# Layer 3's routing weights spread by TensorE, the norms' inverse roots on GpSimd, and a re-planned order

## The chip, the cores and the metric

One Trainium2 chip. One program runs on all 8 cores at once; four cores share each of the two batch rows, and no core talks to another. The metric is the device time in microseconds of the slowest core. Die 0 is cores 0 to 3, die 1 cores 4 to 7.

## The reference, cut to what matters

The input is 2 rows of 1024 tokens of 128 numbers. A first block (layernorm, attention of 16 heads with a cluster term, an MLP) is followed by a network of four layers, which has most of the work:

```python
x = hidden_states                     # (2, 1024, 128)
for l in range(4):
    res = x
    h = _rms(x, ln1_w[l])             # x * rsqrt(mean(x*x) + 1e-5) * w
    h = _attention(h, ...)            # causal, 16 heads of 64, 4 key heads
    x = jnp.clip(res + h, -100.0, 100.0)
    res = x
    h = _rms(x, ln2_w[l])
    # _moe: probs = softmax(h @ wr); the best 2 of 8 experts, normed to sum 1 -> comb
    for e in range(8):
        hh = jax.nn.silu(h @ wg[e]) * (h @ wu[e])
        out = out + comb[..., e:e + 1] * (hh @ wd[e])
    x = jnp.clip(res + out, -100.0, 100.0)
return x
```

The result is layernormed and added to the network's input. All arithmetic is float32 in effect: projections and scores run as products of high and low halves.

## The kernel before, in words

Each core computes layers 0 to 2 for all 1024 tokens of its row and layer 3 only for the 256 tokens it owns. The 1024 tokens are two halves of 512; attention runs over 8 "heads" n (4 key groups in each half), and a layer's second half overlaps the experts of the first half and the next layer's projections.

All five engines have one hand-built program order. It comes from a planner, `network_order()`: every piece of work is a stage with an engine, a name, a cost and what it needs, and `scheduled()` lays the stages out by their longest chain to the end plus a table of offsets for each kind (`NETWORK_LEAD`), with a window of choice for each engine (`NETWORK_SLACK`). Each engine then issues its list strictly in that order; semaphore waits stand ahead of each instruction. The names that matter here:

- A network norm q is `Nc` (clip, VectorE), `Ns` (square, ScalarE), `Nv` (sum, VectorE, L2837), `Nd` (logarithm and exponential, ScalarE, L1951 and L1953: a first inverse root y), `Nw` (mean square, VectorE, L2844), `Ni` (one Newton step on y in `refine`, three VectorE instructions, L2707, L2709, L2711, on 4 or 2 columns), `Nm` (scaling, ScalarE, L1959), `T` (transposes, TensorE, L2133), `Nh` and `Nl` (high and low half, ScalarE and VectorE). There are 15 of them.
- Routing: `G` (logits, TensorE), `Ga`, `Gr`, `Gb` (ranks and weights, VectorE), `Gt` (transpose, TensorE, L2519), `Gc` (copy to `wrow`, 8 x 512, ScalarE, L2050), `Gd` (`wrow` to DRAM, L1608), and for each expert `B` (one row of it from DRAM to all 128 partitions of `spread`, L1617, three buffers). `Gd` and `B` are issued by the sync engine's queue, in order with the loads of the experts' weights.
- An expert unit n (half an expert): `Ug` and `Uu` (gate and up products, three matmuls each, L2304 to L2306), `Si` (silu into `gate`, L2063), `Hw` (gate times up, left in the up product's PSUM bank, L2900), `Hf` (times `spread`, into `gate`, L2905), `Y` (down product, L2472). The bank is free after `Hf`.
- Attention: `S` on TensorE (scores, L2393 and L2394), `S` on ScalarE (exponential, L1991), `S` on GpSimd (running sum of the probabilities, `xw`, L1742), `V` (L2416), `D` (denominator, L2431, then L2698 and L2701), `O` (L2442 and L2868). Maxima: `M` (L2362, L2752, L2749), `X` (the two halves of a split maximum joined, L2759), `J` (turned, L2374).
- GpSimd also has `A` (L1760), `L` (L1766 and L1769) and `El` (low halves of expert weights, L1776), all in one order with its `S`.

In layer 3, unlike layers 0 to 2, nothing of a next layer overlaps the experts: when the last attention tile is done, one norm, one routing, 16 units of 256 columns and the closing layernorm follow.

## Time and profile before

| | |
|---|---|
| median of 3 runs | 1492.29 us (1491.82 to 1492.93) |
| the profiled execution | 1494.72 us, span of its slowest core (7) 1492.9 us |
| spans of the 8 cores in it | 1474.9 to 1492.9 us |
| busy: TensorE, VectorE, ScalarE, GpSimd | 1364.1, 1063.0, 833.3, 795.5 us |

The span runs from a core's first instruction to its last; 1.8 us of the execution lie around it. Core 7 is the one shown. Busy shares are means over stages that differ, so the stages are read one at a time. "PEclk" is the TensorE clock that was granted, as a share of full speed.

### The profile page before, as it was taken

What the parts mean: (1) busy time and instruction counts of PE and PEld (TensorE: products, weight loads), DVE (VectorE), ACT (ScalarE), POOL (GpSimd) and SP (SyncE); (2) the same over time, 40 slices, a digit from 0 to 9 for tenths busy, and PEclk for the clock granted to TensorE, in tenths of its full rate; (3) what the DMA queues carried; (4) which work ended last, traced back from release to release, by engine and by line L of the source; (5) the groups of instructions that cost most, each with busy time, mean ns of one, the idle gap of its engine ahead of it and who ended that gap; (6) DMA issues with size and microseconds to landing.
All of it is one profiled execution on the core that took longest, in us unless ns stands there. A gap on an engine that the chain in (4) does not pass through costs nothing. (4 is left out here: it accounts for less than half of the span.)

```text
span 1492.9 us, 34978 instructions; the slowest of 8 cores (1474.9 to 1492.9 us)
## 1 busy us (share of the span) xinstructions
PE 1364.1 (91%) x13427; PEld 956.1 (64%) x13427; DVE 1063.0 (71%) x1961; ACT 833.3 (56%) x1583; POOL 795.5 (53%) x660
## 2 busy tenths in 40 slices
PE   5899999987999999989999999899999999797866
PEld 3455455455767777766767777666677777565545
DVE  6777777568887867696877767687987654565634
ACT  5278666756555555655545556555555554354443
POOL 3334000055676597853675697842778984143531
PEclk9799999998999999999999999999999999697877
DMA  4456203053524421443424322352423213253202
GB/s 111 69 116 134 45 2 68 20 115 94 135 59 111 108 51 33 112 105 108 101 59 124 94 52 60 85 140 61 99 56 83 63 48 100 71 135 73 56 2 64
DMA packets 99860, 120.26 MB, mean 81 GB/s; under 512 B 25080, under 2 KB 67648, under 8 KB 99696
## 3 DMA queue, kind: packets, MB, share of 16 engines
q1 hardware_dynamic: 99440, 117.97, 33.7%
q8 instruction: 108, 1.77, 0.5%
q14 instruction: 56, 0.46, 0.1%
q10 hardware_dynamic: 256, 0.07, 0.0%
HBM read 47.70 MB, written 2.33 MB: 34 GB/s over the span
## 5 line engine op out<-in xcount | busy, mean ns | idle before, releaser
L1991 ACT ACTIVATE prob<-psA 128x512 f32<-128x512 f32 x480 | 269.3, 583 | 234.0 <-PE psA L2394 172.9
L1742 POOL TENSOR_TENSOR xw<-xw,prob 128x512 f32<-128x512 f32 (+3 forms) x284 | 356.2, 1254 | 50.8 <-ACT prob L1991 21.0
L2416 PE MATMUL psA<-prob,vv 128*32 128x128 f32 (+2 forms) x7680 | 250.2, 273 | 3.9 <-DVE inner L2868 1.5
L2416 PEld LDWEIGHTS psA<-prob,vv 128*32 128x32 f32 x7680 | 198.0, 110 | 52.0 <-issue 38.5
L2393 PE MATMUL psA<-qs,ks 128*128 128x512 f32 x480 | 217.1, 452 | 13.6 <-DMA qs<-mrow 9.1
L1742 POOL TENSOR_TENSOR xw<-prob 128x512 f32<-128x512 f32 x92 | 118.0, 1283 | 174.8 <-ACT prob L1991 147.3
L2362 PE MATMUL psA<-ks,qs 128*128 128x512 f32 (+3 forms) x624 | 195.1, 392 | 13.8 <-DVE mxp L2752 2.8
L2394 PE MATMUL psA<-qs,ks 128*128 128x512 f32 x480 | 192.7, 401 | 0.0
L2752 DVE TENSOR_REDUCE mxp<-psA 128x1 f32<-128x512 f32 (+2 forms) x244 | 155.1, 684 | 45.7 <-PE psA L2362 45.1
L2645 DVE TENSOR_REDUCE mxp<-psA 128x1 f32<-128x1024 f32 x128 | 151.7, 1220 | 48.1 <-PE psA L2203 46.0
L1889 ACT ACTIVATE pr<-psA 128x512 f32<-128x512 f32 x256 | 134.2, 605 | 48.6 <-PE psA L2233 26.5
L2698 DVE RECIPROCAL rden<-psA 128x128 f32<-128x128 f32 x104 | 99.2, 953 | 86.2 <-PE psA L2431 84.7
L2362 PEld LDWEIGHTS psA<-ks,qs 128*128 128x128 f32 x624 | 110.9, 196 | 68.3 <-DVE mxp L2752 17.4
L1760 POOL TENSOR_TENSOR rab<-rab,rbp 128x512 f32<-128x512 f32 (+1 forms) x88 | 107.5, 1233 | 82.3 <-DMA rbp<-rab 82.3
L2749 DVE CUSTOM_DVE_ANT_0 psA<-psA,maskq 128x512 f32<-128x512 f32 (+1 forms) x224 | 136.9, 657 | 15.9 <-PE psA L2362 15.5
L1776 POOL TENSOR_TENSOR el<-est,eh 128x512 fp32r<-128x512 f32 x56 | 71.9, 1284 | 128.3 <-ACT eh L2056 128.2
L2393 PEld LDWEIGHTS psA<-qs,ks 128*128 128x128 f32 x480 | 93.4, 195 | 68.1 <-issue 22.9
L2063 ACT ACTIVATE gate<-psA 128x512 f32<-128x512 f32 (+1 forms) x112 | 63.1, 567 | 101.0 <-PE psA L2306 63.9
L2304 PE MATMUL psA<-xh,eh 128*128 128x512 f32 (+1 forms) x224 | 110.8, 495 | 9.1 <-DVE gate L2905 4.7
L2900 DVE TENSOR_TENSOR psA<-gate,psA 128x512 f32<-128x512 f32 (+1 forms) x112 | 73.2, 657 | 59.8 <-ACT gate L2063 37.1
L2472 PE MATMUL psA<-gate,ed 128*128 128x512 f32 (+1 forms) x224 | 105.0, 567 | 0.0
L2394 PEld LDWEIGHTS psA<-qs,ks 128*128 128x128 f32 x480 | 94.4, 197 | 10.8 <-issue 2.1
(226 smaller groups left out, 2407.5 us busy)
## 6 DMA issues: line engine op xcount, KB each, us to landing
qs<-qt SPq DMA_DIRECT2D x96, 256.0 KB, 4.6
rbp<-rab SPq DMA_DIRECT2D x96, 192.0 KB, 3.6
spread<-routing_weights SPq DMA_DIRECT2D x48, 256.0 KB, 3.7
est<-in_L_ffn_wg SPq DMA_DIRECT2D x56, 128.0 KB, 2.4
est<-in_L_ffn_wu SPq DMA_DIRECT2D x56, 128.0 KB, 2.8
ed<-in_L_ffn_wd SPq DMA_DIRECT2D x56, 128.0 KB, 3.0
qs<-qs SPq DMA_DIRECT2D x24, 256.0 KB, 4.8
rbp<-rab SPq DMA_DIRECT2D x32, 128.0 KB, 2.3
```

The lines of the kernel that those rows point to most:

```text
L1742: g.tensor_tensor(by_head(total, seen), by_head(before, seen), by_head(prob[:, x % PLACES, :], seen), ALU.add).then_inc(s_su, 1)
L1760: g.tensor_tensor(ra[:, w, 0:m], ra[:, w, 0:m], rbp[:, w, 0:m], ALU.add).then_inc(s_ad, 1)
L1889: act(pr1[:, at % 2, h, :], psS1[:, x % 3, :], ACT.Exp).then_inc(s_ex1, 1)
L1991: act(by_head(prob[:, x % PLACES, :], seen), by_head(psS[:, x % 2, :], seen), ACT.Exp, scale=float(HD) ** -0.5).then_inc(s_ex, 1)
L2304: mm(dst, high[:, w0:w1], xhs, start=start, stop=False, skip_group_check=True)
L2362: ins = mm(bank[:, i, :], stack(qs1[j], l)[:, h + i, t * P:(t + 1) * P], ks[g][:, 0, k0:k1], start=(i == 0 and seed is None), stop=not mas ...
L2393: mm(bank, ks[g][:, 0, tile], stack(qs1[j], l)[:, :, qs], start=not masked, stop=False, skip_group_check=True)
L2394: mm(bank, ks[g][:, 1, tile], stack(qs2[j], l)[:, :, qs], start=False, stop=True, skip_group_check=True).then_inc(s_qk, 1)
L2416: ins = mm(psO[T % 2][h * QD:(h + 1) * QD, e * P + seen:(e + 1) * P], vv[:, kt, v0:v0 + QD], prob[:, x % PLACES, h * P + seen:(h + 1) * P] ...
L2645: vec.tensor_reduce(mxp1[:, o % 2, h * TPC + t:h * TPC + t + 1], pair("M", o, t, h), AX.X, ALU.max).then_inc(s_mx1, 1)
L2749: vec.tensor_tensor_reduce(out=bank[:, 0, :], in0=bank[:, 0, :], in1=maskq[k][:, CH - (k1 - k0):CH], scale=1.0, scalar=LOWEST, op0=ALU.add ...
L2752: vec.tensor_reduce(dst, bank, AX.X, ALU.max).then_inc(s_mr, 1)
```

## The change

Four edits.

1. **Layer 3's routing weights.** `Gd` and `B` are gone for layer 3. New stages `Sp` (p = 0 to 3, two experts each) make the spread on TensorE: for each expert a 128 x 256 product of a column of the identity, repeated 128 times, with `wrow` (8 x 256), into one of the two output banks `psO`. `Hf` reads that bank. `Hw` of layer 3 writes into `gate` instead of into the PSUM bank, so the bank is free after `Hw`.
2. **The norms' roots.** `Nw` and `Ni` of all 15 network norms move from VectorE to GpSimd; the Newton step has four instructions there in place of three, each waiting on the one before. The closing layernorm stays on VectorE.
3. **Joined maxima.** `X` is one `tensor_reduce` over both halves in place of a `tensor_tensor` of two inputs.
4. **Order.** Waits ahead of several instructions change places, two waits that others imply are dropped for masked scores, and the tables `NETWORK_LEAD`, `NETWORK_SLACK` and `NETWORK_TURNING` have new values, which changes the order of stages on every engine. The planner's price of `J`'s transfer goes from 2400 to 2900 ns.

```diff
-PORT = ("K", "Wb", "R", "Zb", "X", "Nb", "Zr", "Nc")
-NETWORK_SLACK = {"tensor": 203, "scalar": 160, "vector": 144, "gpsimd": 44, "sync": 154945}
+PORT = ("K", "Wb", "R", "Zb", "Nb", "Zr", "Nc")
+NETWORK_SLACK = {"tensor": 205, "scalar": 81, "vector": 177, "gpsimd": 205, "sync": 8484141}
...
-NETWORK_TURNING = 3280
+NETWORK_TURNING = 4767
...
-        stage("vector", ("Nw", q), 100, ("vector", ("Nv", q)))
-        stage("vector", ("Ni", q), 480, ("scalar", ("Nd", q)), ("vector", ("Nw", q)))
-        stage("scalar", ("Nm", q), 1150 * part, ("vector", ("Ni", q)))
+        stage("gpsimd", ("Nw", q), 100, ("vector", ("Nv", q)))
+        stage("gpsimd", ("Ni", q), 650, ("scalar", ("Nd", q)), ("gpsimd", ("Nw", q)))
+        stage("scalar", ("Nm", q), 1150 * part, ("gpsimd", ("Ni", q)))
...
-        if f == 0:
+        spread_by = ("land", ("B", w))
+        if l == L - 1:
+            p = e // 2
+            spread_by = ("tensor", ("Sp", p))
+            if n % 4 == 0:
+                stage("tensor", ("Sp", p), 2 * 10 + 853, ("scalar", ("Gc", g)), ("vector", ("Hf", n - 5)) if p > 1 else ("vector", ("O", L - 1, LAST[1] - p, 0)))
+        elif f == 0:
...
+                    last = kt + 1 == key_tiles(kind_of(l), n, t)
+                    if kt > 1 and not last:
+                        g_.wait_ge(s_su, summed(l, n, t, kt) - 1)
                     g_.wait_ge(s_ex, x + 5)
-                    if kt > 1:
+                    if kt > 1 and last:
                         g_.wait_ge(s_su, summed(l, n, t, kt) - 1)
...
+                elif what == "Nw":
+                    q = i[0]
+                    _, _, _, n, t0 = network_norm(q)
+                    g_.wait_ge(s_nr, q + 1)
+                    if q > 1:
+                        g_.wait_ge(s_ni, N_RISE * (norm_before(q) + 1))
+                    g.tensor_scalar(msq[:, t0:t0 + n], vsum[:, t0:t0 + n], -0.5 / D, -0.5e-5, ALU.mult, ALU.add).then_inc(s_nw, 1)
+                elif what == "Ni":
...
+                    g_.wait_ge(s_nd, 2 * (q + 1))
+                    g_.wait_ge(s_nw, q + 1)
+                    g.tensor_tensor(r, y, y, ALU.mult).then_inc(s_ni, 1)
+                    g_.wait_ge(s_ni, N_RISE * q + 1)
+                    g.tensor_tensor(r, r, m, ALU.mult).then_inc(s_ni, 1)
+                    g_.wait_ge(s_ni, N_RISE * q + 2)
+                    g.tensor_scalar(r, r, 1.5, None, ALU.add).then_inc(s_ni, 1)
+                    g_.wait_ge(s_ni, N_RISE * q + 3)
+                    g.tensor_tensor(r, r, y, ALU.mult).then_inc(s_ni, 1)
...
+                elif what == "Sp":
+                    p, m, g = i[0], width(L - 1), HALVES * (L - 1)
+                    if p < 2:
+                        t_.wait_ge(s_cth, g + 1)
+                        t_.wait_ge(s_wx, tile_at(L - 1, LAST[1] - p, 0) + 3)
+                    else:
+                        t_.wait_ge(s_hf, UNITS * (L - 1) + 4 * (p - 1))
+                    for k in range(2):
+                        ins = mm(psO[p % 2][:, k * m:(k + 1) * m], ident[0:E, 2 * p + k:2 * p + k + 1].broadcast_to([E, P]), wrow[0:E, 0:m], start=True, stop=True)
+                    ins.then_inc(s_sp, 1)
...
-                vec.tensor_tensor(mxq[:, u % 2, 0:m], mxp[:, 0, 0:m], mxp[:, 1, 0:m], ALU.max).then_inc(s_mr, 1)
+                vec.tensor_reduce(mxq[:, u % 2, 0:m], mxp[:, :, 0:m].rearrange("p a n -> p n a"), AX.X, ALU.max).then_inc(s_mr, 1)
...
-                    vec.tensor_tensor(bank, gate_of(n), bank, ALU.mult).then_inc(s_hw, 1)
+                    vec.tensor_tensor(gate_of(n) if n // UNITS == L - 1 else bank, gate_of(n), bank, ALU.mult).then_inc(s_hw, 1)
...
+                    if n // UNITS == L - 1:
+                        p, m = n // 4 % (E // 2), width(L - 1)
+                        v.wait_ge(s_sp, p + 1)
+                        vec.tensor_tensor(gate_of(n), gate_of(n), psO[p % 2][:, n // 2 % 2 * m:(n // 2 % 2 + 1) * m], ALU.mult).then_inc(s_hf, 1)
+                        continue
```

The other reordered waits are of the same kind: on TensorE in `P`, `W`, `G`, `Ug` and `S`, on ScalarE in `H` and `Si`, on VectorE in `M` and `O`, the wait that is expected to end last is put last. Where a bank's release depended on `Hf` of a layer-3 unit, it now depends on `Hw`.

## Rows read from the trace of the kernel before

**Rows 1.** The profile's page: busy us, share of the span, instructions.
```profile
PE 1364.1 (91%) x13427; PEld 956.1 (64%) x13427; DVE 1063.0 (71%) x1961; ACT 833.3 (56%) x1583; POOL 795.5 (53%) x660
```

**Rows 2.** Windows, core 7: busy PE, PEld, DVE, ACT, POOL; clock, DMA, GB/s.
```profile
420.00:1260.00 840.00, 808.79 (x9445) 599.04 (x9445) 623.74 (x1221) 463.83 (x855) 573.69 (x452) 0.99 0.34 84
1260.00:1492.90 232.90, 182.26 (x1597) 131.57 (x1595) 125.73 (x285) 101.96 (x213) 84.55 (x83) 0.81 0.27 66
840.00:870.00 30.00, 29.79 (x484) 23.57 (x488) 19.91 (x41) 19.47 (x37) 28.29 (x23) 1.00 0.27 69
1459.00:1466.00 7.00, 2.08 (x9) 1.46 (x7) 1.44 (x4) 1.90 (x6) 1.27 (x1) 0.50 0.26 91
1466.00:1471.00 5.00, 5.00 (x20) 4.70 (x21) 2.88 (x8) 2.03 (x4) 2.01 (x2) 0.52 0.31 85
1471.00:1484.50 13.50, 13.49 (x89) 12.14 (x87) 8.12 (x20) 4.95 (x12) 3.10 (x3) 1.00 0.32 89
```

**Rows 3.** Timeline of the end, core 7: layer 3's norm, routing and first experts.
```profile
1450.77 0.16 DVE L2707 TENSOR_TENSOR rstd<-std 128x2 f32<-128x2 f32 x1 [0.40 <-ACT std L1953]
...
1451.35 0.70 ACT L1959 ACTIVATE normed<-inner_own,rstd 128x128 f32<-128x128 f32 x2 [0.62 <-DVE rstd L2711]
...
1459.37 0.38 ACT L2050 ACTIVATE wrow<-psA 8x256 f32<-8x256 f32 x1
...
1465.42 1.09 DVE L2905 TENSOR_TENSOR gate<-psA,spread 128x256 f32<-128x256 f32 x3 [4.08 <-DMA spread<-routing_weights]
...
1465.90 0.58 PE L2304 MATMUL psA<-xh,eh 128*128 128x256 f32 x1 [4.45 <-DVE gate L2905]
...
1482.53 1.96 PE L2472 MATMUL psA<-gate,ed 128*128 128x256 f32 x8
```

**Rows 4.** Timeline, core 7: a norm of layer 0; the last row, transposes of a later norm.
```profile
439.88 0.84 DVE L2707 TENSOR_TENSOR rstd<-std 128x4 f32<-128x4 f32 x1 [0.56 <-ACT std L1953]
...
442.01 1.19 DVE L2711 SCALAR_TENSOR_TENSOR rstd<-rstd,std 128x4 f32<-128x4 f32 x1
...
443.23 1.29 ACT L1959 ACTIVATE normed<-inner,rstd 128x128 f32<-128x128 f32 x4 [2.38 <-DVE rstd L2711]
...
444.57 0.66 PE L2133 MATMUL psA<-ident,normed 128*128 128x128 f32 x4 [2.08 <-ACT normed L1959]
...
1033.52 0.66 PE L2133 MATMUL psA<-ident,normed 128*128 128x128 f32 x4 [1.06 <-ACT normed L1959]
```

**Rows 5.** Timeline of GpSimd in the same norm.
```profile
439.43 1.28 POOL L1742 TENSOR_TENSOR xw<-xw,prob 128x512 f32<-128x512 f32 x1
...
441.92 1.26 POOL L1742 TENSOR_TENSOR xw<-xw,prob 128x512 f32<-128x512 f32 x1
```

**Rows 6.** Lines by themselves: smallest, median and largest ns of one, first and last start.
```profile
L2759 DVE TENSOR_TENSOR mxq<-mxp x16: 165/569/998, 425.2 to 1431.1; 128x16 f32<-128x16 f32 x12, 128x4 f32<-128x4 f32 x4
...
L2787 DVE TENSOR_REDUCE psA<-psA x7: 200/233/233, 448.2 to 1455.0; 128x32 f32<-128x64 f32 x6, 128x16 f32<-128x32 f32 x1
```

**Rows 7.** Groups of GpSimd by shape: count, busy us and mean ns, idle before.
```profile
L1742 POOL TENSOR_TENSOR xw<-xw,prob 128x512 f32<-128x512 f32 x264 | 342.3, 1296 | 48.2 <-ACT prob L1991 20.3 <-POOL xw L1742 0.4
...
L1742 POOL TENSOR_TENSOR xw<-xw,prob 128x128 f32<-128x128 f32 x8 | 3.6, 454 | 1.1 <-ACT prob L1991 0.2
```

**Rows 8.** Timeline of GpSimd in layer 3's last head.
```profile
1437.22 1.28 POOL L1742 TENSOR_TENSOR xw<-prob 128x512 f32<-128x512 f32 x1 [4.82 <-ACT prob L1991]
1438.64 6.72 POOL L1742 TENSOR_TENSOR xw<-xw,prob 128x512 f32<-128x512 f32 x6
```

**Rows 9.** Who waited, whole span: the joined maxima's turn, and the denominators.
```profile
  DVE mxq L2759: 3.1, 10
...
  POOL xw L1742: 18.5, 17
```

**Rows 10.** Spans and mean clock of the fastest and the slowest core.
```profile
core 5: 1474.9 us, clock 0.967
...
core 7: 1492.9 us, clock 0.949
```

More of the change, by code:

```diff
@@ L735, in readers @@
         return [("scalar", ("Nh", *i)), ("vector", ("Nl", *i))]
+    if what == "Uu" and unit(i[0])[0] == L - 1:
+        return [("vector", ("Hw", *i))]
     engine, name = {"P": ("vector", "P"), "W": ("scalar", "W"), "M": ("vector", "M"), "J": ("scalar", "J"), "G": ("vector", "Gb"), "Gt": ("scalar", "Gc"),
@@ L855, in turn_maximum @@
         stage("sync", item, 560, ("scalar", item))
-        stage("land", item, 2400, ("sync", item))
+        stage("land", item, 2900, ("sync", item))
     def released(x):
@@ L951, in expert_unit @@
         stage("vector", ("Hw", n), 68 + 536 * part, ("scalar", ("Si", n)), ("tensor", ("Uu", n)))
-        stage("vector", ("Hf", n), 68 + 536 * part, ("vector", ("Hw", n)), ("land", ("B", w)))
+        stage("vector", ("Hf", n), 68 + 536 * part, ("vector", ("Hw", n)), spread_by)
         stage("tensor", ("Y", n), 10 + 853 * part, ("vector", ("Hf", n)))
@@ L1330, in emptied @@
             if what == "Uu":
-                return [(s_hf, i[0] + 1)]
+                return [(s_hw if unit(i[0])[0] == L - 1 else s_hf, i[0] + 1)]
             if what == "Y":
@@ L2071, in _ @@
                     a.wait_ge(s_za, 2)
-                    act(nz2, nz, ACT.Square).then_inc(s_zs, 1)
+                    act(nz2, nz, ACT.Square).then_inc(s_zd, 1)
                 elif what == "Zd":
@@ L2310, in project @@
                 g, b, dst = GROUP[n], ROW[n], bank_of("P", l, n, w)
+                if w or n not in FIRST:
+                    vacant("P", l, n, w)
+                t_.wait_ge(s_nl, NORM_AT[l, 0, b] + 1)
+                if w == 0 and n in FIRST:
+                    vacant("P", l, n, w)
                 if l:
@@ L2384, in scores2 @@
                         t_.wait_ge(s_zero, zeroed(g))
-                if x == 0:
-                    t_.wait_ge(s_ex1, N_EX1)
-                if unit_before_step(x) is not None:
-                    t_.wait_ge(s_si, unit_before_step(x) + 1)
-                t_.wait_ge(s_ex, x + 3)
                 masked = on_diagonal(k, n, t, kt)
@@ L2392, in scores2 @@
                     t_.wait_ge(s_sz, l * len(MASKED[0]) + MASKED[k][n, t, kt] + 1)
+                else:
+                    t_.wait_ge(s_ex, x + 3)
+                    if unit_before_step(x) is not None:
+                        t_.wait_ge(s_si, unit_before_step(x) + 1)
                 mm(bank, ks[g][:, 0, tile], stack(qs1[j], l)[:, :, qs], start=not masked, stop=False, skip_group_check=True)
@@ L2837, in _ @@
                     vec.tensor_reduce(vsum[:, t0:t0 + n], norm_space(q), AX.X, ALU.add).then_inc(s_nr, 1)
-                elif what == "Nw":
-                    q = i[0]
-                    _, _, _, n, t0 = network_norm(q)
-                    v.wait_ge(s_nr, q + 1)
-                    if q > 1:
-                        v.wait_ge(s_ni, N_ROOT * (norm_before(q) + 1))
-                    vec.tensor_scalar(msq[:, t0:t0 + n], vsum[:, t0:t0 + n], 1.0 / D, 1e-5, ALU.mult, ALU.add).then_inc(s_nw, 1)
-                elif what == "Ni":
-                    q = i[0]
-                    _, _, _, n, t0 = network_norm(q)
-                    v.wait_ge(s_nd, 2 * (q + 1))
-                    v.wait_ge(s_nw, q + 1)
-                    refine(slice(t0, t0 + n), s_ni, N_ROOT * q)
                 elif what == "Nl":
```

60 lines of the change are left out of this document (32 added, 28 removed), and 32 rows, old and new, of tables (FIXED, NETWORK_LEAD).

## The prediction, made before the change was run

> **What bounds the kernel now.** I read the page first, for where TensorE has gaps: it is busy 91% of the span [rows 1], and the page's slices have it near full except in the first block and in the last sixth. The windows give the two regimes on core 7. From 420 to 1260 us TensorE is busy 808.8 of 840 us at a clock of 0.99: 31.2 us idle, scattered over the changes from one layer to the next. From 1260 us to the end it is busy 182.3 of 232.9 us, 50.6 us idle, at a clock of 0.81 [rows 2]. So in the middle a change gains only what TensorE waits for or does less of; in layer 3, where nothing overlaps the chains, each step of a chain counts, and an idle stretch is followed by matmuls at the lower of the two clock levels (1.2 and 2.4 GHz): from 1459 to 1466 the granted clock is 0.50 with TensorE idle 4.9 of 7 us, it stays near 0.52 for the next 5 us of unbroken work, and is 1.00 after that [rows 2]. Then I read the end in order of time, one norm in the middle with GpSimd beside it, and last the small instructions by themselves.
>
> **Edit 1, the spread.** Before, `wrow` is ready at 1459.75, the weights are in SBUF at 1465.42, and TensorE, whose up products have no free bank until `Hf` has run, stands still 4.45 us of that time [rows 3]. After it, TensorE is without a gap to about 1484.5 [rows 2, 3]. The new path is `wrow`, then two fp32 products of 256 columns. `Y` is such a product too: 8 of its records take 1.96 us at full clock, two records for a product, so 0.44 us each (0.5 with the last one's end) [rows 3]; at half clock 0.88. `Sp` is two of them: 0.88 or 1.76 us. Eight products add 3.5 us of TensorE at full clock, none of it there before. After 1465.90 the old kernel ran 25 groups of three matmuls and 16 `Y` (counted in the timeline; the windows' 20 and 89 records agree with 25 x 3 + 16 x 2 = 107): 18.6 us, of which at full clock 25 x 0.36 + 16 x 0.44 = 16.0 and 2.6 for the time at half clock. From 1459.8 on the new one has 27 groups (two of them ran before the stall), 16 `Y` and four `Sp`: 27 x 0.36 + 7.0 + 3.5 = 20.2 us at full clock, and if the clock again takes some 5 us of work to rise, 2.5 us more. It ends near 1482.5 in place of 1484.5: **-2.0 us**. The eight spreads and one store also leave the sync queue, where they stood ahead of weight loads behind waits on `Hf`; the loads come earlier, which I cost at nothing, as TensorE did not wait for weights there. Ends: the weights of the last experts become the wait instead (0), or all runs at full clock (-4.5, as 24.7 us of work and stall become 20.2). What is late next is TensorE itself. The second `Sp` pair needs `Hf` of the first, so it can't run ahead; it sits between units that are in any case ready.
>
> **Edit 2, the roots.** In the middle, the first and the last of three VectorE instructions on four columns take 0.84 and 1.19 us [rows 4], and each ends when the 1.3 us instruction that GpSimd is running ends (440.72 against 440.71, 443.20 against 443.18) [rows 5]. With GpSimd idle the same instruction takes 0.16 us [rows 3]. So the Newton step waits for GpSimd by a lock that both need, and from the first of them to the scaling 3.35 us pass (439.88 to 443.23) [rows 4]. Ten norms lie in layers 0 to 2 with attention beside them like this one, the shortest with one of the three instructions at 0.16 and the longest with none; in layer 3's norm, where nobody competes, ScalarE waits 0.62 us for all three [rows 3]. On GpSimd: from 1296 ns for 512 columns and 454 for 128 the slope is 2.2 ns a column, leaving about 0.18 us for one of 4 columns [rows 7]. Where an instruction waits on the one before it, starts are 1.42 us apart for 1.28 of work (1437.22 to 1438.64) [rows 8], a gap of 0.14. Four steps: 4 x 0.32 = 1.3 us. GpSimd must first end what it is running, 0 to 1.28 us, 0.5 taken as a mean (GpSimd is busy 574 of 840 us, half of 1.28 times 0.68 is 0.44) [rows 2]. So 1.8 us in place of 3.35.
> TensorE's idle time just before the transposes is 2.08 us in the norm shown, and so it is at the same place of layer 1; at the other half change it is 1.06 us, again in two layers [rows 4]. The other six show none. I take 1.6 + 1.6 + 0.5 + 0.5 = **-4.2 us**, between nothing (the next wait is as late) and the whole 6.3. Where nobody competes the step gets longer, 0.6 to 1.3 us, and three such norms are on the path: the first of the network, the pair after layer 2's last attention, and layer 3's last one, 3 x 0.7 = **+2.1 us** (bounds: 0.8, from 0.9 us for four steps without a gap, and 4.8, from 2.2 us, if each step costs the 0.55 of a short instruction). What is queued behind: `Ni` waits for ScalarE, and GpSimd's sums, `A`, `L` and `El` stand behind it; the 15 norms add about 15 x 5 x 0.3 = 23 us of GpSimd to 795 [rows 1].
> The Trainium skill ("SBUF — State Buffer", section "Who interferes with whom") has the pair of ports as an exclusive lock for whole instructions, taken by whoever comes first, also against GpSimd. Each of the four new steps could then stand behind a VectorE instruction with two SBUF inputs; by that rule the moved norm would not be free of the lock but would pay it on the other side. No row of before shows a GpSimd instruction of 4 columns, and what that would cost is the first rival's price.
>
> **Edit 3, the join.** `tensor_tensor` of 16 columns takes 165 to 998 ns, median 569; a `tensor_reduce` of such a size 200 to 233 ns [rows 6]. That is 0.35 us x 16 of VectorE, but TensorE waited for it only 3.1 us in ten cases [rows 9]: **-1 us**, between 0 and -3.
>
> **Edit 4, the waits.** None of them is shown as an instruction. The nearest row is the gap of 0.14 us between dependent GpSimd instructions [rows 8], in which one or two waits are handled. Putting the wait that ends last at the end of the list can save a part of that; for GpSimd's sums that are not a tile's last, the own result is now waited for first, and where GpSimd is the slow one that may add as much. TensorE waited 18.5 us for such sums [rows 9]. I take 0, between -3 and +2.
>
> **Edit 4, the order.** It moves stages on every engine and queue: experts' loads, projections and maxima against attention. No row shows the new order. What it can gain is bounded by TensorE's idle time, 31 us in the middle and 51 in layer 3 [rows 2]; what it can lose is of the same kind. How strongly small shifts act is seen between cores that run the same program: 1474.9 and 1492.9 us, with mean clocks of 0.967 and 0.949 [rows 10]. I take -1.5 us, as layer 3's idle leaves more to gain than to lose, between -15 and +12.
>
> **The sum.** -2.0 - 4.2 + 2.1 - 1 + 0 - 1.5 = -6.6 us. On the profiled execution, 1494.7 becomes 1488.1; its time is 2.4 above the median, so 1492.3 - 6.6 = 1485.7 us for a median of runs.
>
> **The rivals.** *GpSimd becomes the one that is waited for (slower).* It is in order: while `Ni` waits for ScalarE's two instructions (0.55 us) and runs its four steps, sums of the attention stand still, up to 0.6 + 1.3 us a norm, and up to 0.7 us more for each step that the lock holds up. For: from 840 to 870 us GpSimd is busy 28.3 of 30 us beside a TensorE at 29.8 [rows 2], and TensorE already waited 18.5 us for sums [rows 9]. Against: the norms lie at half changes, where GpSimd has more room. It decides once a norm's stretch leaves GpSimd less than about 2 us of free time; then ten norms cost 1.9 each plus 0.3 of lock, +22 us less the 4 that were lateness anyway, of which TensorE has gaps for half: +9, and with the other terms (-2.0 + 2.1 - 1 - 1.5) some +7: 1499 us.
> *The order gains much.* If it closes a quarter of layer 3's 51 us of idle time, and part of the half clock goes with it, -10 to -12: 1476 us. For: clock 0.81 over 233 us [rows 2] means that gaps cost twice. Against: layer 3's chains (last sum, denominator, reciprocal, output) are fixed.
> *The terms hold and the order gives them back, or the stalls only move.* Each norm's gain is TensorE's only if nothing else is as late; if the VectorE parts of other chains come last instead, only edit 1 and 3 remain against +2.1: 1491 to 1493 us, no change.
> *The order loses in layer 3.* A gap of 3 us at two places with the clock after it at half for 5 us: +8 to +10 against -5: 1497 us.
>
> **How the numbers follow.** Forecast, 1480 to 1489.2: 0.38. Order gains much, under 1480: 0.22. No change: 0.18. GpSimd as the new wait: 0.12. Order loses: 0.10. A measurement of this kernel tells 0.2%, 3.0 us, from no change: faster (under 1489.3) 0.60, same 0.18, slower (over 1495.3) 0.22. The range of 8 in 10 runs from 1473, halfway into the second case, to 1499, the price of the GpSimd rival. The forecast's own range is 1480 to 1489.
>
> **What would show it.** Edit 1: `Hf` of the first unit starts 2 to 4 us after `wrow` in place of 5.7, and TensorE has no gap of over 2 us there; the stretch from `wrow` to the last `Y` falls from 24.7 to about 22.7 us. Edit 2: exponential to scaling at 1.3 us with GpSimd free and about 1.8 with it busy; no GpSimd step of 4 columns over 0.3 us. If such steps show 0.5 us or more, the lock holds on this side too. Edit 3: L2759's successor at about 0.2 us each time. The order: idle time of TensorE after 1260 us, 50.6 before. I am wrong if that idle time grows by more than 5 us, or if TensorE's wait for sums goes well over 18.5 us.

## The result, and the profile after

| | before | after |
|---|---|---|
| median | 1492.41 us (4 runs, 1491.82 to 1492.93) | 1465.82 us (4 runs, 1463.85 to 1466.12) |
| profiled execution; spans of the 8 cores | 1494.72 us; 1474.9 to 1492.9 us | 1463.85 us; 1455.5 to 1462.0 us |

The ratio is 0.9819, with an interval of 0.9802 to 0.9836: 27 us faster. The prediction was 1485.7 us with a range of 1473 to 1499, so the direction was as forecast, the size four times too small, and the result lies outside the range.

The profile's page after, of core 1, to be set beside [rows 1]: busy us, share, instructions.

```profile
PE 1347.8 (92%) x13443; PEld 949.1 (65%) x13443; DVE 1035.1 (71%) x1901; ACT 826.5 (57%) x1583; POOL 811.1 (55%) x735
```

GpSimd has 75 more instructions (15 norms x 5) and 15.6 us more work; VectorE has 27.9 us less. To find the place I cut every core's run at three marks: the start of the first clip of the network, the last pair of clips ahead of layer 3, and the start of the very last clip (the 7 us of the closing layernorm behind it are in no part). Means over the 8 cores: head 433.5 us before and 437.4 after, **middle 833.3 and 807.8**, layer 3 210.4 and 206.4. So 25.5 us come out of the middle, 4.0 out of layer 3, and the head gives 3.9 back. How far two executions differ by themselves is seen between after and e3 below, which are the same up to layer 3: heads of 437.4 and 439.7 us, middles of 807.8 and 807.9.

The same middle on core 7 in the windows (columns as in [rows 2]), before:

```profile
436.50:1272.10 835.60, 803.62 (x9424) 595.71 (x9423) 613.53 (x1199) 462.45 (x852) 574.33 (x451) 0.99 0.33 83
```

and after, then two windows of its last experts:

```profile
436.70:1244.30 807.60, 794.57 (x9428) 592.16 (x9420) 586.33 (x1161) 459.65 (x855) 585.17 (x498) 1.00 0.36 87
...
1430.00:1437.00 7.00, 6.78 (x39) 5.88 (x40) 4.00 (x11) 2.83 (x9) 2.50 (x2) 1.00 0.30 85
1437.00:1442.00 5.00, 5.00 (x40) 4.78 (x38) 2.87 (x8) 2.97 (x8) 2.58 (x2) 1.00 0.39 119
```

On core 7 TensorE's idle time in the middle falls from 32.0 to 13.0 us, and its busy time by 9.0 for the same number of matmuls within four; the means of the 8 cores are 32.5 to 12.9 us idle and 5.9 us less busy. In the windows of the last experts the granted clock is 1.00, where [rows 2] had 0.50 and 0.52 for 12 us.

What TensorE's matmuls waited for in the middle, core 7, largest first (sum in us, times, longest), before:

```profile
PE psA L2393 <- DMA qs<-mrow: 8.2, 6, 2.3
PE psA L2133 <- ACT normed L1959: 5.2, 3, 2.1
PE psA L2304 <- DVE mxq L2749: 3.8, 2, 1.9
```

and after:

```profile
PE psA L2470 <- POOL xw L1757: 2.6, 6, 0.6
...
PE psA L2401 <- DVE mxq L2802: 1.6, 2, 0.8
PE psA L2169 <- ACT normed L1995: 1.6, 6, 0.4
...
PE psA L2432 <- DMA qs<-mrow: 0.6, 1, 0.6
```

The first row before is the scores' wait for the transfer of the turned maxima (`J`), the second the transposes' wait for the norm's scaling, and all rows with `mxq` and `mxp` are waits for VectorE's maxima: together 8.5 us before, 2.5 after.

The end in order of time after, core 7, to be set beside [rows 3]:

```profile
1430.33 0.36 ACT L2086 ACTIVATE wrow<-psA 8x256 f32<-8x256 f32 x1
...
1431.95 1.99 PE L2575 MATMUL psA<-wrow,ident 8*128 8x256 f32 x8
...
1433.18 2.08 DVE L2944 TENSOR_TENSOR gate<-gate,psA 128x256 f32<-128x256 f32 x6 [0.63 <-PE psA L2575]
...
1433.87 1.99 PE L2511 MATMUL psA<-gate,ed 128*128 128x256 f32 x8
```

From `wrow` ready (1430.69) to the first `Hf` it is 2.5 us, 5.7 before. The two first spread pairs, 8 records, take 1.99 us, as 8 records of `Y` do.

The norm of layer 0, core 7, to be set beside [rows 4] and [rows 5]:

```profile
439.41 0.20 ACT L1989 ACTIVATE std<-std 128x4 f32<-128x4 f32 x1
440.21 0.19 POOL L1764 TENSOR_SCALAR msq<-vsum 128x4 f32<-128x4 f32 x1
440.55 0.20 POOL L1772 TENSOR_TENSOR rstd<-std 128x4 f32<-128x4 f32 x1
440.83 0.20 POOL L1774 TENSOR_TENSOR rstd<-rstd,msq 128x4 f32<-128x4 f32 x1
441.12 0.22 POOL L1776 TENSOR_SCALAR rstd<-rstd 128x4 f32<-128x4 f32 x1
441.42 0.20 POOL L1778 TENSOR_TENSOR rstd<-rstd,std 128x4 f32<-128x4 f32 x1
...
441.65 1.28 ACT L1995 ACTIVATE normed<-inner,rstd 128x128 f32<-128x128 f32 x4 [1.03 <-POOL rstd L1778]
...
442.99 0.66 PE L2169 MATMUL psA<-ident,normed 128*128 128x128 f32 x4 [0.21 <-ACT normed L1995]
```

From the end of the exponential to the scaling it is 2.04 us, of which the chain of four steps is 1.10; 3.38 us before. I call this the root stretch. There are eight norms that start between 440 and 1035 us; their root stretches on core 7 add up to **26.4 us before** (2.4 to 4.1 each) and **13.7 after** (1.2 to 2.1). This sum is given for each experiment.

The small instructions by themselves after, the root's first and last step and the join of the maxima [rows 6]: smallest, median and largest ns.

```profile
L1772 POOL TENSOR_TENSOR rstd<-std x15: 193/198/325, 280.7 to 1419.8; 128x4 f32<-128x4 f32 x14, 128x2 f32<-128x2 f32 x1
...
L1778 POOL TENSOR_TENSOR rstd<-rstd,std x15: 194/199/201, 281.6 to 1420.6; 128x4 f32<-128x4 f32 x14, 128x2 f32<-128x2 f32 x1
...
L2809 DVE TENSOR_REDUCE mxq<-mxp x16: 161/184/191, 426.8 to 1399.5; 128x16 f32<-128x32 f32 x12, 128x4 f32<-128x8 f32 x4
```

Who waited, whole span, core 7: before, the scaling for the root and the transposes for the scaling, then the same after (sum in us, times, longest).

```profile
ACT normed L1959 <- DVE rstd L2711: 20.8, 12, 3.0
...
PE psA L2133 <- ACT normed L1959: 14.1, 6, 4.7
```

```profile
PE psA L2169 <- ACT normed L1995: 12.1, 10, 5.1
ACT normed L1995 <- POOL rstd L1778: 8.9, 13, 1.2
```

ScalarE's wait for the roots fell by 11.9 us, TensorE's for the scaling by only 2.0. Read like that, the roots would hardly matter. The experiments say otherwise.

One wait grew: TensorE's for GpSimd's sums, over the whole span, which was 18.5 us in 17 cases [rows 9]:

```profile
POOL xw L1757: 25.3, 35
```

The 0.325 us of the root's longest first step is one norm's, near 365 us, and it is there on every core (0.318 to 0.326 us). On core 7:

```profile
364.26 0.69 DVE L2915 TENSOR_TENSOR ks<-rab,ks 64x512 fp32r<-64x512 f32 x1
...
364.68 0.33 POOL L1772 TENSOR_TENSOR rstd<-std 128x4 f32<-128x4 f32 x1 [0.37 <-ACT std L1989]
```

VectorE is in the middle of an instruction with two inputs in SBUF, and GpSimd's step ends 0.06 us after it, on all 8 cores. No other root step of core 7 started under such an instruction of VectorE, and none took more than 0.24 us.

### The profile page after: what moved, and what is told of

Same layout as the page of the kernel before. It is cut to its first block, busy times and chain, and to the rows that moved or that the text cites. A ratio compares the mean times of both kernels' runs of the same rounds, so it can differ in the third digit from the quotient of the medians.

```text
span 1462.0 us, 34894 instructions; the slowest of 8 cores (1455.5 to 1462.0 us)
## 1 busy us (share of the span) xinstructions
PE 1347.8 (92%) x13443; PEld 949.1 (65%) x13443; DVE 1035.1 (71%) x1901; ACT 826.5 (57%) x1583; POOL 811.1 (55%) x735
## 4 chain that ended last, share of the span: by engine, by line
PE 58%; POOL 14%; DVE 11%; issue 7%; ACT 6%; DMA 2%; SPq 1%; POOLq 0%; DVEq 0%; ACTq 0%
POOL xw L1757 10%; PE psA L2455 7%; PE psA L2401 5%; PE psA L2432 5%; PE psA L2258 4%; PE psA L2511 4%; PE psA L2433 4%; PE psA L2239 4%; PE psA L2340 4%; PE psA L2269 4%; PE psA L2341 3%; PE psA L2342 3%; PE psA L2481 2%; DVE mxp L2802 2%; POOL rab L1796 2%
## 5 line engine op out<-in xcount | busy, mean ns | idle before, releaser
L2027 ACT ACTIVATE prob<-psA 128x512 f32<-128x512 f32 x480 | 265.2, 584 | 232.8 <-PE psA L2433 180.1
L2455 PE MATMUL psA<-prob,vv 128*32 128x128 f32 (+2 forms) x7680 | 244.2, 273 | 3.1 <-ACT prob L2027 0.9
L2455 PEld LDWEIGHTS psA<-prob,vv 128*32 128x32 f32 x7680 | 201.2, 110 | 38.0 <-issue 27.7
L2432 PE MATMUL psA<-qs,ks 128*128 128x512 f32 x480 | 211.7, 442 | 5.4 <-ACT psA L2048 2.5
L2433 PE MATMUL psA<-qs,ks 128*128 128x512 f32 x480 | 189.0, 395 | 0.0
L2432 PEld LDWEIGHTS psA<-qs,ks 128*128 128x128 f32 x480 | 92.1, 192 | 50.1 <-ACT prob L2027 17.7
L2433 PEld LDWEIGHTS psA<-qs,ks 128*128 128x128 f32 x480 | 92.7, 193 | 9.7 <-issue 1.4
L2937 DVE TENSOR_TENSOR psA<-gate,psA 128x512 f32<-128x512 f32 x96 | 66.3, 696 | 41.9 <-ACT gate L2099 34.2
```

What stands on the lines that cost most here:

```text
L2027: act(by_head(prob[:, x % PLACES, :], seen), by_head(psS[:, x % 2, :], seen), ACT.Exp, scale=float(HD) ** -0.5).then_inc(s_ex, 1)
L2432: mm(bank, ks[g][:, 0, tile], stack(qs1[j], l)[:, :, qs], start=not masked, stop=False, skip_group_check=True)
L2433: mm(bank, ks[g][:, 1, tile], stack(qs2[j], l)[:, :, qs], start=False, stop=True, skip_group_check=True).then_inc(s_qk, 1)
L2455: ins = mm(psO[T % 2][h * QD:(h + 1) * QD, e * P + seen:(e + 1) * P], vv[:, kt, v0:v0 + QD], prob[:, x % PLACES, h * P + seen:(h + 1) * P] ...
```

## The experiments

The theory: the norms' chain sets the pace in the middle even where TensorE shows no idle time at the transposes, and the shorter roots are the largest term. The rivals: the new order is, or the shorter VectorE work and the waits are. All of these kernels compute the whole reference. Differences in us are differences of ratios times 1492.4, each to some 2 to 4.5 us either way, so a difference under some 4 us isn't told apart from nothing by the times alone; there the parts of the run and the rows of waits carry what is said. "Idle" is TensorE's idle time in the middle, mean of the 8 cores.

| run | ratio (interval) | against after | head / middle / layer 3 | idle | root stretches |
|---|---|---|---|---|---|
| before | 1 | +27 | 433.5 / 833.3 / 210.4 | 32.5 | 26.4 |
| after | 0.9819 (0.9802-0.9836) |  | 437.4 / 807.8 / 206.4 | 12.9 | 13.7 |
| e1 | 0.9913 (0.9886-0.9940) | +14 | 433.5 / 821.8 / 209.2 | 26.0 | 20.2 |
| e2 | 0.9980 (0.9967-0.9993) | +24 | 440.5 / 828.8 / 208.6 | 28.2 | 21.1 |
| e3 | 0.9839 (0.9824-0.9853) | +3.0 | 439.7 / 807.9 / 210.1 | 13.1 | 13.8 |
| e4 | 0.9938 (0.9921-0.9955) | +17.8 | 440.9 / 823.9 / 207.0 | 25.7 | 23.3 |
| e5 | 0.9957 (0.9934-0.9980) | +21 | 434.9 / 827.1 / 212.8 | 30.0 | 20.3 |
| e6 | 0.9868 (0.9848-0.9887) | +7.3 | 440.2 / 813.5 / 210.0 | 17.3 | 13.6 |
| e7 | 0.9848 (0.9828-0.9867) | +4.3 | 438.5 / 811.6 / 206.3 | 15.4 | 13.7 |
| e8 | 0.9981 (0.9964-0.9997) | +24.2 | 438.0 / 825.7 / 213.5 | 26.4 | 25.9 |
| e9 | 0.9801 (0.9781-0.9820) | -2.7 | 438.7 / 806.8 / 207.0 | 12.4 | 13.0 |
| e10 | 0.9817 (0.9800-0.9834) | 0 | 437.9 / 809.5 / 207.2 | 14.7 | 13.6 |
| e11 | 0.9848 (0.9831-0.9865) | +4.3 | 440.1 / 810.8 / 208.4 | 15.9 | 13.9 |
| e12 | 0.9926 (0.9907-0.9945) | +16 | 432.5 / 824.8 / 213.1 | 20.9 | 22.8 |
| e13 | 1.0137 (1.0107-1.0167) | +47 | 434.0 / 848.0 / 216.9 | 40.2 | 32.5 |
| e14 | 0.9843 (0.9816-0.9870) | +3.6 | 438.2 / 810.7 / 207.7 | 15.8 | 13.7 |
| e15 | 0.9822 (0.9793-0.9851) | 0 | 439.1 / 807.1 / 208.3 | 12.4 | 13.7 |
| e16 | 0.9880 (0.9853-0.9907) | +9 | 440.1 / 816.6 / 206.4 | 15.6 | 12.3 |
| e17 | 0.9902 (0.9874-0.9931) | +12.4 | 438.9 / 819.3 / 208.5 | 19.1 | 13.7 |

**e1 and e2: order and code apart.** e1 keeps before's order and DRAM spread and takes the roots, the join and the waits; the two root stages are put into GpSimd's list where the plan has them in time. e2 takes after's order with `Sp`, and puts roots, join and waits back.

```diff
 # e1, on before
+    NETWORK[a].remove(name)
+    NETWORK[b].insert(next((i for i, other in enumerate(NETWORK[b]) if STAMP[b, other] > at), len(NETWORK[b])), name)
+for q in range(NORMS):
+    for what in ("Nw", "Ni"):
+        move((what, q), "vector", "gpsimd")
```

> The order of before with the roots on GpSimd (each placed by its planned start), the join as one reduction and the waits of after; layer 3's weights still go through DRAM. By the theory that the new order closed TensorE's idle time in the middle, this is only -3 to -6 us against before (the blind terms for roots, join and waits) and TensorE's idle time from the first half-layer's clip to layer 3 stays near 30 us of 32. By the rival that the small steps did it (roots off the lock, join, waits), it is -15 to -25 us with that idle time under 12.

> The order of after with roots on VectorE, the join as tensor_tensor and the waits of before; layer 3's spread on TensorE stays. By the order theory it keeps 15 us or more of the 26.6 (below 1477 us). By the rival of the small steps it gives back 15 to 25 of them (1481 to 1491 us).

Measured: e1 is 13 us faster than before, e2 only 3.0. The code alone is worth about half, the order alone almost nothing, and 13 + 3 is short of 27: they need each other. Each alone leaves most of the idle time, 26.0 and 28.2 us. The wait for the transfer of the turned maxima, 8.2 us on core 7 before, goes with the order: it is 7.2 to 10.3 us (means of the 8 cores) in the four kernels with before's lists (before, e1, e5, e13) and at most 1.4 in all the others. e2, with the roots on VectorE, has waits for VectorE's maxima in its place.

**e3: the spread back, on after.** `Gd` and `B` of layer 3 again, `Sp` gone.

```diff
-                stage("tensor", ("Sp", p), 2 * 10 + 853, ...)
...
-    if what == "Uu" and unit(i[0])[0] == L - 1:
-        return [("vector", ("Hw", *i))]
```

> After, with layer 3's routing weights through DRAM again; all engines have the same order up to layer 3's last experts. The blind price of this edit alone is 2.0 us: 1467.8 us, Hf of the first unit some 5.7 us after wrow in place of 2 to 4. If the end's gain is mostly this edit it costs 3 us or more; if weights or the clock hide it, under 1 us.

Measured +3.0 us, which by the times alone is within noise, layer 3 +3.7, the middle unchanged (+0.1). Its end in order of time, core 7:

```profile
1433.12 0.36 ACT L2076 ACTIVATE wrow<-psA 8x256 f32<-8x256 f32 x1
...
1438.41 1.09 DVE L2921 TENSOR_TENSOR gate<-psA,spread 128x256 f32<-128x256 f32 x3 [3.33 <-DMA spread<-routing_weights]
...
1438.89 0.58 PE L2330 MATMUL psA<-xh,eh 128*128 128x256 f32 x1 [3.71 <-DVE gate L2921]
```

The stall of [rows 3] is back: 4.9 us from `wrow` ready to `Hf`, TensorE idle 3.7 us, its first matmul after it 0.58 us. From `wrow` ready (1433.48) to the start of the last clip (1459.16) it is 25.7 us, in after 21.0.

**e4 and e5: the roots alone, from both sides.** e4 puts them back on VectorE on after; e5 moves only them to GpSimd on before.

```diff
 # e4, on after
+        move((what, q), "gpsimd", "vector")
...
+                    refine(slice(t0, t0 + n), s_ni, N_ROOT * q)
```

> After, with only the norms' roots back on VectorE, at their planned places. The blind price is 2.1 us of gain (4.2 less 2.1), so 1468 us. By the rival of the small steps the norms are where the middle's idle time went, and this gives back 10 us or more; the three instructions then take up to 1.2 us each again.

> Before, in its own order, with only the norms' roots on GpSimd. The blind price was -2.1 us (0.9986). If the roots' true worth is what taking them back from after showed (some 18 us) and does not need the new order, it is -10 us or more (under 0.993). If the old order can't use the freed time, -3 to -8 us.

Measured: e4 +17.8 us, the middle +16.1 with 9.6 us more of root stretches; e5 6.4 us faster than before, the middle -6.2 with 6.1 us less. In e4 TensorE's wait for the scaling over the whole span is 12.2 us, in after 12.1. The time that the roots cost doesn't stand in that row. It stands in the middle's rows of the maxima; core 7 of e4:

```profile
PE psA L2397 <- DVE mxq L2795: 4.9, 2, 2.5
PE psA L2165 <- ACT normed L1991: 2.9, 2, 1.5
PE psA L2397 <- DVE mxp L2795: 2.9, 1, 2.9
...
PE psA L2165 <- DVE mxp L2795: 2.5, 2, 1.3
```

With two smaller rows, TensorE waits 14.1 us for VectorE's maxima there, 2.5 in after; at the transposes it is 1.3 us more than after. VectorE's list is in order, and the maxima are what stands behind the roots in it. e5 shows the same from the other side: its waits for the maxima are all but gone (8.5 us before), while the wait at the transposes is 6.0 us, 5.2 before:

```profile
PE psA L2172 <- ACT normed L1998: 6.0, 6, 1.3
```

The trace of before shows how. In the norm at 636 us the root's three steps wait at the lock, a maximum stands right behind them in VectorE's list, and TensorE waits for it with a projection of the next layer; the root's last step and TensorE's matmul:

```profile
638.21 1.18 DVE L2711 SCALAR_TENSOR_TENSOR rstd<-rstd,std 128x4 f32<-128x4 f32 x1
...
640.20 0.47 PE L2304 MATMUL psA<-xh,wah 128*128 128x512 f32 x1 [1.93 <-DVE mxq L2749]
```

Four such places, each with a maximum right behind a root, make 6.7 of before's 8.5 us. So what the roots give here, they give through VectorE's list, and not at the transposes. In e5 a part of it is lost again: the scores' waits for the transfer (10.3 us on core 7) and for exponentials (3.9, 0.7 before) are longer. Neither list was planned for the roots where e4 and e5 put them, which is part of both prices.

**e8 and e13: the chain made longer.** Five more dependent multiplications by 1.0 on GpSimd's root, on after (e8) and on e5 (e13). Results and the other engines' work stay as they are.

```diff
-        N_ROOT, N_RISE = 3, 4
+        N_ROOT, N_RISE = 3, 9
...
+                    for i in range(4, N_RISE):
+                        g_.wait_ge(s_ni, N_RISE * q + i)
+                        g.tensor_scalar(r, r, 1.0, None, ALU.mult).then_inc(s_ni, 1)
```

> After, with five more dependent GpSimd steps in each root (times 1.0), some 1.5 us more of chain for each of 15 norms, and nothing on VectorE. Theory A (VectorE's occupied time): under 6 us over after, mostly the three norms at layer 3 and the opening (3 x 1.5). Theory B (chain length): 12 us or more over after.

> The kernel before in its own order with the roots on GpSimd and five more dependent steps in each root (1.5 us of chain). In the new order those steps cost 18 us in the middle stretch (from the first half's clip to layer 3), over 1:1. If the norms' chain is on the path in the old order too, this is +12 us or more in the same stretch against the roots alone (827 us becomes 839); if the old order has slack around its norms, +3 to +8, which would say why the same edit gives -6 us there and -16 in the new order.

Measured: e8 +24.2 us. Its norm of layer 0, core 7:

```profile
442.06 1.44 POOL L1781 TENSOR_SCALAR rstd<-rstd 128x4 f32<-128x4 f32 x5
...
443.53 1.28 ACT L1998 ACTIVATE normed<-inner,rstd 128x128 f32<-128x128 f32 x4 [2.58 <-POOL rstd L1781]
```

Each norm grows by 1.5 us, and the eight norms together by 12.2. (A ninth lies in the middle, at 1077 us in after, but its scaling stands 82 us behind its exponential in after and in e8, so nothing waits for its root.) The middle grows by 17.9 us: 13.5 of idle time and 4.4 of busy time. Core 7 of e8, then of e13, whose middle grows by 20.9 us over e5, 10.2 idle and 10.6 busy:

```profile
PE psA L2172 <- ACT normed L1998: 13.5, 8, 1.9
PE psA L2473 <- POOL xw L1757: 4.1, 7, 1.3
...
437.00:1262.00 825.00, 798.68 (x9432) 596.39 (x9420) 585.94 (x1161) 460.35 (x855) 595.24 (x543) 0.99 0.35 85
```

```profile
PE psA L2175 <- ACT normed L2001: 15.1, 6, 2.8
...
433.70:1282.10 848.40, 808.54 (x9424) 602.21 (x9423) 585.72 (x1163) 461.90 (x852) 592.93 (x542) 0.98 0.34 82
```

The added length comes out where the prediction looked for it: at the transposes TensorE waits 13.5 us in e8, 1.6 in after, and 15.1 in e13, 6.0 in e5. The longer root also holds up the sums behind it in GpSimd's list, a second way in which it could have cost, but that wait is 4.1 us against 2.6. The busy time goes with the clock: granted 0.99 in e8 against 1.00 in after, and 0.98 in e13 against 1.00 in e5. So the norms' chain has almost no slack in either order; made longer, it costs about its length in idle time and, with the lower clock, 1.5 times its length in e8 and 1.5 to 1.7 in e13 (with and without the ninth norm, whose scaling follows its root in that order). That doesn't say what a shorter chain gives: e5 and e9 ask that.

**e9: the chain made shorter.** Five instructions, but only two dependent ones after the first three.

```diff
-                    g.tensor_tensor(r, r, m, ALU.mult).then_inc(s_ni, 1)
+                    g.tensor_tensor(a, y, m, ALU.mult).then_inc(s_ni, 1)
+                    g.tensor_scalar(c, y, 1.5, None, ALU.mult).then_inc(s_ni, 1)
```

> After, with the Newton step on GpSimd as five instructions of which only two wait for an earlier one (y*y, y*m, 1.5*y side by side, then a product and a sum), in place of four that each wait. If a start costs 0.2 us without and 0.3 with a wait, the chain goes from 1.2 to some 1.1 to 1.2 us, so within 3 us of after. If the gap between dependent ones is larger than that, -3 to -6 us against after.

Measured -2.7 us, root stretches 13.0: the right sign, but not told apart from after. On core 7 the wait at the transposes is 0.6 us in place of 1.6. It is the fastest version seen, 1463.97 us.

**e12, e16, e18: the tables.** e12 is after's stages with before's `NETWORK_LEAD`, `NETWORK_SLACK` and `NETWORK_TURNING`. e16 is e9 with before's `"Row"` entries only. e18 sets back one price.

```diff
 # e18
-        stage("land", item, 2900, ("sync", item))
+        stage("land", item, 2400, ("sync", item))
```

> After's stages and code, planned with the offsets, the windows and the turning price of before. By the order theory of the first batch the tables alone are worth 3 us (1469). If tables and stages only work together (tables found for these stage costs), it gives back 8 us or more.

> After with the wider Newton step, and in the planner's table the entries of the first block's last part (Row) as before, all others new. After reaches its first clip 4 us later than before does and the old tables reach it 5 us earlier than after. If that is the Row entries' doing and the middle doesn't depend on them, this is 4 to 6 us faster than after (1460 us). If the tables only work whole, the middle loses more than that and it is slower than after.

> After, with the planner's price for the maxima's transfer at 2400 ns again in place of 2900, and all else new. Nothing of the code changes but the order that the planner makes. If tables and prices only work together, as the old tables under new stages (+16 us) and the mixed tables (+10 us) suggest, it is 5 us or more over after; if the price is a small thing, within 3 us.

Measured: e12 +16 us, e16 +9 (12 behind e9, its nearest). Its root stretches are 22.8 though the roots are on GpSimd. Norm of layer 0, core 7:

```profile
433.97 0.20 ACT L1988 ACTIVATE std<-std 128x4 f32<-128x4 f32 x1
434.00 1.29 POOL L1756 TENSOR_TENSOR xw<-xw,prob 128x512 f32<-128x512 f32 x1
435.25 1.28 POOL L1795 TENSOR_TENSOR rab<-rab,rbp 128x512 f32<-128x512 f32 x1
436.48 0.20 POOL L1771 TENSOR_TENSOR rstd<-std 128x4 f32<-128x4 f32 x1
...
437.58 1.28 ACT L1994 ACTIVATE normed<-inner,rstd 128x128 f32<-128x128 f32 x4 [0.61 <-POOL rstd L1777]
```

The root's input is there at 434.17, but GpSimd's list has a sum and an `A` ahead of it, and it starts at 436.48. In after it is the `Nw` at 440.21 that follows the last sum directly. So with the new tables the roots stand at the right place in GpSimd's order, 9 us of root stretches; e1 and e5, in before's order, have long stretches as well (20.2 and 20.3). But TensorE's wait at the transposes is 1.6 us in e12 as in after; its idle time is longer at other places (attention's outputs and probabilities), so what the stretches are worth in the 16 us isn't shown. e16, with root stretches of 12.3, is 9.8 us longer in the middle than e9, though only the entries for the first block's last part differ, and the head didn't come back to 433 (440.1): this part of the table can't be changed back alone. e18, from one number, has profiled spans of 1494.4 to 1505.8 us; its fastest run was 1504.61 us against 1490.28 for before's, and there is no ratio for it. Its root stretches are short (14.0), its middle is 834.6, layer 3 216.6. So a plan for the same instructions can cost 40 us, which was no case of mine.

**e6, e10, e11, e15: the waits.** e6 puts all of them back, e10 those of TensorE, e11 that of GpSimd, e15 those of ScalarE and VectorE.

```diff
 # e11, on after
-                    if kt > 1 and not last:
-                        g_.wait_ge(s_su, summed(l, n, t, kt) - 1)
                     g_.wait_ge(s_ex, x + 5)
-                    if kt > 1 and last:
+                    if kt > 1:
```

> After, with all waits in the old places. The blind price was 0 (-3 to +2). What the three runs so far leave over: -13 us for roots, join and waits together in the old order. If the waits have a part in it, this gives back 3 us or more; by the blind term it is within 3 us of after (1463 to 1469).

> After, with only TensorE's waits in the old places (projections, values, scores, routing, gate products). All waits back cost 7 us. If they were TensorE's, this gives 5 us or more over after; if they were those of the other engines, under 2.

> After, with only the waits of GpSimd's sums in the old order (exponential first, own result last, for all of them). If the new order of these two is worth much, 3 us or more over after; my blind text held that it could cost as much as it saves, then it is within 2 us, or faster than after.

> After, with the waits of ScalarE and VectorE in the old places. All waits cost 7 us, GpSimd's alone 4, TensorE's alone 0: what is left, some 3 us, should be here; under 1 us would say that the parts don't add up.

Measured: e6 +7.3, e11 +4.3, e10 and e15 nothing. The reordering of GpSimd's one wait is the part that shows: in the middle TensorE waits 5.7 us for sums on core 7 of e11, 2.6 in after, and the middle is 3.0 us longer. The two others had no effect alone, and the parts don't add up to e6. GpSimd's sums, core 7, first in after, then in e11:

```profile
511.84 5.43 POOL L1757 TENSOR_TENSOR xw<-xw,prob 128x512 f32<-128x512 f32 x4
```

```profile
516.05 5.56 POOL L1754 TENSOR_TENSOR xw<-xw,prob 128x512 f32<-128x512 f32 x4
```

Less the last one's 1.29 us, a start every 1.38 us in place of 1.42. That is 0.04 us each, against the sign I had feared; over the 200 or so such sums of core 7 that follow one another the median is 1.37 us in after, 1.43 in e11.

**e14: the join back, on after.**

```diff
-                vec.tensor_reduce(mxq[:, u % 2, 0:m], mxp[:, :, 0:m].rearrange("p a n -> p n a"), AX.X, ALU.max).then_inc(s_mr, 1)
+                vec.tensor_tensor(mxq[:, u % 2, 0:m], mxp[:, 0, 0:m], mxp[:, 1, 0:m], ALU.max).then_inc(s_mr, 1)
```

> After, with the joined maxima as tensor_tensor again. The blind price was 1 us (0 to 3), so 1465 to 1469 us. If a join behind GpSimd's lock holds a whole head's path (maxima, turn, transfer), it costs more than its own 6 us of VectorE time and gives 6 us or more.

Measured +3.6 us, the middle +2.9, of which TensorE's wait for the join itself is 2.6 on core 7, none in after. The group in e14 (count, busy us and mean ns, idle before), where in after the 16 joins take 2.9 us, 180 ns in the mean:

```profile
L2809 DVE TENSOR_TENSOR mxq<-mxp 128x16 f32<-128x16 f32 (+1 forms) x16 | 9.0, 565 | 0.4
```

**e7 and e17: VectorE as busy as before.** Beside GpSimd's roots, VectorE also does the four old instructions of 13 norms into a buffer that nobody reads, at the roots' planned time (e7, where VectorE also has to wait for ScalarE's exponential) or 5 us later (e17).

```diff
 # e17, on e7
-        at = STAMP["gpsimd", (what, q)]
+        at = STAMP["gpsimd", (what, q)] + 5000
```

> After, with the roots on GpSimd as they are, and for 13 of the 15 norms VectorE also runs the four small instructions at the planned places of the roots, into a scratch tile that nobody reads. The chain stays short; only VectorE's time and the waiting at the lock come back. Theory A (VectorE's occupied time and what queues behind it is what the roots cost): 10 us or more over after, near the 1483 of the roots back. Theory B (the length of the norm's chain is what cost): under 4 us over after.

> As the kernel in which VectorE runs the four small instructions beside the roots on GpSimd, but these stand 5 us later in VectorE's planned order, where GpSimd is at its sums again, so that they do wait at the lock (at their first place they took 0.16 to 0.5 us). The norm's chain is untouched. If VectorE's time at the lock is itself worth much, 8 us or more over after; if it is the chain that counts, under 5 us, little more than the 5 of the first place.

Measured: e7 +4.3, e17 +12.4 us, root stretches 13.7 in both. The unused instructions in e17, core 7, which compete there with GpSimd's sums, in groups by shape (one of the four kinds; the others take 559, 422 and 412 ns):

```profile
L2911 DVE SCALAR_TENSOR_TENSOR spare<-std,msq 128x4 f32<-128x4 f32 x12 | 5.1, 425 | 0.0
```

In e7 the two last kinds take 159 and 152 ns: planned at the same time as GpSimd's small root steps, they hardly meet its sums, and e7 said less than I had hoped. In e17 they take 0.42 us, so there they do. The 16.9 us of them that lie in the middle cost 11.5 us there, 6.2 of it idle time, with the root stretches unchanged: VectorE's own time is on the path as well, at about two thirds of its length. The first theory, the chain alone, was too narrow.

## Why the prediction was wrong

**Edit 1: the mechanism was right, the size too small.** The wait for DRAM went, and `Hf` comes 2.5 us after `wrow`, in the 2 to 4 given. e3 prices it at 3.0 us (3.7 in layer 3), for -2.0 and bounds of 0 and -4.5. The stretch from `wrow` to the last `Y`, for which 22.7 us were given, is 19.6 on every core, where it was 22.7 to 24.8 before, 24.0 in the mean. What I had allowed for and didn't come is the half clock: it was 1.00 from 1430 us on (windows of after), and by itself that was to make -4.5 of the -2.0.

**Edit 2 failed, and not in its length.** I gave 1.8 us in place of 3.35 for a root, and the eight norms show 1.7 in place of 3.3; steps of 0.3 us, and they are 0.28 to 0.30 apart. Where nobody competes it got longer, as predicted: the three norms by 1.0, 0.4 and 0.55 us on core 7, 1.9 in place of 2.1. The step that failed is the -4.2: I priced the roots by TensorE's idle time just before the transposes ("The other six show none") and by nothing else. The reading of these gaps was right, but the roots also stood in VectorE's list ahead of other work. e4 prices them at 17.8 us on after, e5 at 6.4 on before, and both put the time at TensorE's waits for VectorE's maxima (14.1 us against 2.5 in e4, next to nothing against 8.5 in e5), while the wait at the transposes moves by about 1 us. e17 shows with the chain unchanged that VectorE's time by itself is on the path. The chain's length counts too: made longer, it comes out in full at the transposes (e8, e13), with a lower clock behind it. Neither the maxima nor the clock in the middle had a term in the sum.

The rule of the Trainium skill, "SBUF — State Buffer", section "Who interferes with whom", by which whichever comes first keeps the other out, agrees with both sides here. VectorE's step of 4 columns takes 0.42 us in the mean beside GpSimd's sums in e17, 0.15 in e7. GpSimd's first step took 0.325 us in the one norm in which it started under a VectorE instruction with two inputs in SBUF, 0.20 otherwise. "No GpSimd step over 0.3 us" missed by that one in fifteen; the cost of it, 0.13 us, is nothing beside what the rival had set aside.

**Edit 3 was mis-sized.** Length right (0.18 us, 0.2 predicted), worth 3.6 us in place of 1, by e14, which is outside the 3 given but no further than its own noise. VectorE's saving is 6.1 us, and TensorE's listed wait, from which the 1 was taken, was 3.1.

**The waits were mis-sized.** 0 predicted between -3 and +2; e6 says -7.3, of which -4.3 is GpSimd's. The mechanism I feared (the own result first, so slower where GpSimd is the slow one) has the wrong sign: 1.38 us from start to start in place of 1.42, and TensorE's wait for sums in the middle is 3.1 us shorter with it.

**The order was right alone, and wrong in company.** I took -1.5, and alone (e2 with `Sp` and its 2 to 3 us in it) it is near nothing. With the new stages it is -11 to -16: e1 is 14 us behind after, of which 3.0 is the spread that it lacks, and e12 is 16. Of e1's 13 us more of idle time in the middle, 9 are the wait for the turned maxima's transfer, which no term of the prediction named. I had costed each edit by itself and added.

**The rivals.** *GpSimd as the one that is waited for* came in a small part: TensorE's wait for sums rose from 18.5 to 25.3 us, the sign under which I had called myself wrong, of which e4, with the roots off GpSimd, keeps 21.7. But it cost nowhere near the +9 that I had priced. *The order gains much* had the number nearest to the result, 1476, but by closing idle time in layer 3, and that is not where it came from: layer 3 gave 4.0 us, nearly all of it edit 1's. *The stalls only move* is refuted by the result itself: the middle's idle time fell by 19.6 us. The terms by knock-out add up to 17.8 + 16 + 7.3 + 3.6 + 3.0 = 47.7 us, for a gain of 27: each one, taken away, also takes something from the others, so none of them is a share of the 27.

**What stays open.** Why the middle's busy time fell by 5.9 us from before to after: the clock, 0.99 to 1.00, gives a part, and no run divides it. Why e10, e11 and e15 fall short of e6 by 3 us, which is within their intervals. Why e12's and e18's lists cost what they do: e18 says that an order can be worth more than the whole gain, but no run divides it.

## What to carry to other kernels

An instruction that leaves an engine with a fixed order frees two things: the chain that waits for its result, and everything that stands behind it in that engine's list. Price both; the second was the larger here, and it shows only in the waits of one stage, read for the bottleneck engine alone. A chain at whose end the bottleneck shows no gap can still be without slack: test it by making it longer by a known amount, which needs one line and no new order, and don't take the result for what a shorter chain gives. Prices of edits found by taking each one away overlap, so compare them with what each gives alone.

## What the runs showed of the hardware

- GpSimd's instructions on 4 columns take 0.19 to 0.22 us, and dependent ones start 0.28 to 0.31 us apart, in five more of them as well (1.44 us for 5). VectorE's step beside GpSimd's sums took 0.41 to 0.56 us in the mean, by itself 0.15.
- The lock works in the other direction too: a GpSimd step that started under a VectorE `tensor_tensor` with both inputs in SBUF took 0.32 us in place of 0.20 and ended 0.06 us after it, on all 8 cores.
- The clock granted over the middle doesn't follow the sum of TensorE's idle time: on core 7 it was 1.00 with 13 us idle (after) and with 29 (e5), 0.99 with 26 (e8) and 0.98 with 40 (e13).
- A `tensor_reduce` on VectorE over 32 values a row is not held up by GpSimd (0.161 to 0.191 us in 16 cases), a `tensor_tensor` over 16 is (mean 0.565 us).
- Of two waits ahead of a GpSimd sum, the order matters: own result first 1.38 us from start to start, last 1.42 us (medians of some 200: 1.37 and 1.43).
- A product of K = 8 with 256 columns in fp32 takes TensorE as long as one of K = 128: 8 records 1.99 us.
